# A Mamba block with a mixture of experts: other places for ScalarE's pieces, a stacked float32r projection of dt, four gate product buffers, softplus's last sum on GpSimd

## The diff under test

The stack of rows that `x_proj` yields is now 64 rows of two parts, each with 16 rows of B, 8 of dt and 8 of dt again; the second part becomes the rounding error of the first. The projection of dt multiplies this stack by weights laid out to match (rounded, remainder, rounded), in one float32r matmul for each half of the channels where a float32 matmul over 8 rows stood. C moves to rows 64 to 79. ScalarE gets slots of its own for pieces that so far used TensorE's, and many slots of all engines move, the GLU among them: TensorE from 31 to 33, VectorE from 33 to 35. The gate products `hg` have four buffers in place of two. GpSimd does both sums of softplus in a row, and VectorE only the product with `xc`, in slot 41 in place of 44.

```diff
     BC = 2 * N
-    STACK = 3 * BC
+    PART = N + 2 * R
+    STACK = 2 * PART
     PAIRS = E * F // P
-    assert PAIRS == N and STACK == 3 * E and T * P == L and L == 512
-    AT = {"yT": 5, "m": 10, "glu": 31, "fin": 34, "xT": 7, "logits": 19, "conv0": 13, "conv1": 16, "xdbl": 22,
-          "dt": 25, "z0": 40, "z1": 43, "gT": 28}
-    AT_ACT = {"xn": 4, "moe": 5, "exp": 28, "round": 29, "ln": 34, "residual": 40}
-    AT_DVE = {"yz": 4, "glu": 33, "fin": 36, "stats": 1, "xT": 10, "gates": 22, "xc0": 16, "xc1": 19, "bc": 26,
-              "z0": 41, "z1": 46, "dt": 44}
-    AT_POOL = {"norm": 1, "chosen": 24, "rest": 32, "sum": 36}
+    assert PAIRS == N and PART == BC and R + N < PART and T * P == L and L == 512
+    AT = {"yT": 5, "m": 11, "glu": 33, "fin": 36, "xT": 7, "logits": 17, "conv0": 13, "conv1": 16, "xdbl": 20,
+          "dt": 25, "z0": 38, "z1": 40, "gT": 29}
+    AT_ACT = {"yT": 5, "m": 11, "glu": 33, "xT": 7, "logits": 17, "conv0": 15, "conv1": 16, "xdbl": 21,
+          "dt": 25, "z0": 38, "z1": 40, "gT": 30, "xn": 4, "moe": 4, "exp": 28, "round": 29, "ln": 36,
+          "residual": 41}
+    AT_DVE = {"yz": 4, "glu": 35, "fin": 38, "stats": 3, "xT": 10, "gates": 22, "xc0": 16, "xc1": 21, "bc": 24,
+          "z0": 40, "z1": 41, "dt": 41}
+    AT_POOL = {"norm": 1, "chosen": 20, "rest": 31, "sum": 36}
     JOBS = {"yT": ["yT0", "yT1"], "m": ["m"], "glu": ["g1", "g0"], "fin": ["fin0", "fin1"], "xT": ["xnT", "xn2T"],
...
         win_tap = hC[:, 3].rearrange("p h (k d) -> p (h k) d", d=D)
-        dtw_pad = relu_s[:, 2, 0:H * (STACK + R)].rearrange("p (h c) -> p h c", h=H)
+        dtw_pad = relu_s[:, 2, 0:H * STACK].rearrange("p (h c) -> p h c", h=H)
...
         gw_t = sb("gw_t", [P, 2, D])
-        dtw_t = sb("dtw_t", [P, H, P])
-        xp_t = sb("xp_t", [P, H, STACK + R])
+        dtw_t = sb("dtw_t", [STACK, H, P], f32r)
+        xp_t = sb("xp_t", [P, H, STACK + N])
         diag_d = sb("diag_d", [P, H, P])
...
         rows = sb("rows", [P, L])
-        crow, dtr = rows[STACK - N:STACK], rows[STACK:STACK + R]
+        crow = rows[STACK:STACK + N]
         dexp = sb("dexp", [P, H, L])
...
         Gs = sb("Gs", [P, 2, 2, L])
-        hg = sb("hg", [P, 2, L])
+        hg = sb("hg", [P, 4, L])
...
                 pool.wait_ge(rounded_ready, s.b + 1)
-                nc.gpsimd.tensor_tensor(drest[:], dexp[:], drest[:], ALU.subtract).then_inc(rest_ready, 1)
+                nc.gpsimd.tensor_tensor(drest[:], dexp[:], drest[:], ALU.subtract)
...
                 pool.wait_ge(ln_ready, s.b + 1)
-                nc.gpsimd.tensor_tensor(dln[:], dln[:], drelu[:], ALU.add).then_inc(sum_ready, 1)
+                nc.gpsimd.tensor_tensor(dln[:], dln[:], drelu[:], ALU.add)
+                nc.gpsimd.drain()
+                nc.gpsimd.tensor_tensor(dt[:, s.par], dln[:], drest[:], ALU.add).then_inc(dt_ready, 1)
...
                 if reused:
-                    pool.wait_ge(moe_done, n - 2)
-                nc.gpsimd.tensor_tensor(hg[:, i % 2], relu_s[:, i % 4], Gs[:, i // 2 % 2, i % 2],
+                    pool.wait_ge(moe_done, n - 4)
+                nc.gpsimd.tensor_tensor(hg[:, i % 4], relu_s[:, i % 4], Gs[:, i // 2 % 2, i % 2],
                                         ALU.mult).then_inc(hg_ready, 1)
...
                 act.wait_ge(c_stored, 16 * s.b + 16)
-                to_sbuf(rows[2 * BC:STACK + R], ps[2 * BC:STACK + R, RING + k]).then_inc(dtr_ready, 1)
+                to_sbuf(crow, ps[STACK:STACK + N, RING + k]).then_inc(crow_ready, 1)
...
             to_sbuf(gw_t[:], ps[:, 5, 0:2 * P].rearrange("p (h m) -> p h m", h=2))
-            to_sbuf(dtw_t[STACK:STACK + R], ps[STACK:STACK + R, 5, 2 * P:4 * P].rearrange("p (h m) -> p h m", h=H))
+            to_sbuf(dtw_t[:], ps[0:STACK, 5, 2 * P:4 * P].rearrange("p (h m) -> p h m", h=H))
             act.wait_ge(prep_pe, 5)
             xp_ps = ps[:, 6, 0:H * (R + BC)].rearrange("p (h c) -> p h c", h=H)
-            for k in range(3):
-                to_sbuf(xp_t[:, :, k * BC:(k + 1) * BC], xp_ps[:, :, R:R + BC])
-            to_sbuf(xp_t[:, :, STACK:STACK + R], xp_ps[:, :, 0:R])
+            for k in range(2):
+                to_sbuf(xp_t[:, :, k * PART:k * PART + N], xp_ps[:, :, R:R + N])
+                for at in (k * PART + N, k * PART + N + R):
+                    to_sbuf(xp_t[:, :, at:at + R], xp_ps[:, :, 0:R])
+            to_sbuf(xp_t[:, :, STACK:STACK + N], xp_ps[:, :, R + N:R + BC])
             to_sbuf(sel_t[:, 0], ps[:, 6, P:P + E]).then_inc(split_hi, 1)
...
                         back_moe(before(s))
-                    if at == AT["yT"]:
+                    if at == AT_ACT["yT"]:
                         back_yT(stage, s)
-                    if at == AT["m"]:
+                    if at == AT_ACT["m"]:
                         back_gelu(stage, s)
-                    if at == AT["glu"]:
+                    if at == AT_ACT["glu"]:
                         back_glu(stage, s)
...
                         front_xn(after(s))
-                    if at == AT["xT"]:
+                    if at == AT_ACT["xT"]:
                         front_xT(stage, s, after(s))
-                    if at == AT["logits"]:
+                    if at == AT_ACT["logits"]:
                         front_logits(stage, s)
                     for part in range(CONVS):
-                        if at == AT[f"conv{part}"]:
+                        if at == AT_ACT[f"conv{part}"]:
                             front_conv(stage, s, part)
-                    if at == AT["xdbl"]:
+                    if at == AT_ACT["xdbl"]:
                         front_xdbl(stage, s, after(s))
-                    if at == AT["dt"]:
+                    if at == AT_ACT["dt"]:
                         front_dt(stage, s)
...
                 dve.wait_ge(hi_ready, s.b + 1)
-                dve.wait_ge(dtr_ready, s.b + 1)
+                dve.wait_ge(crow_ready, s.b + 1)
                 k, _ = ring(stage, now, "xdbl")
-                nc.vector.tensor_tensor(bc2[BC:2 * BC, s.par], ps[BC:2 * BC, RING + k], bc2[BC:2 * BC, s.par],
+                nc.vector.tensor_tensor(bc2[PART:, s.par], ps[PART:STACK, RING + k], bc2[PART:, s.par],
                                         ALU.subtract).then_inc(emptied[k], 1)
...
-                dve.wait_ge(sum_ready, s.b + 1)
-                dve.wait_ge(rest_ready, s.b + 1)
-                nc.vector.tensor_tensor(dt[:, s.par], dln[:], drest[:], ALU.add).then_inc(dt_ready, 1)
-                nc.vector.drain()
+                dve.wait_ge(dt_ready, s.b + 1)
                 nc.vector.tensor_tensor(dtu[:, s.par], dt[:, s.par], xc[:], ALU.mult).then_inc(dtu_ready, 1)
...
             dve.wait_ge(w_in, 16 * LOADS)
-            nc.vector.tensor_copy(dtw_pad[:, :, STACK:], dtw[:]).then_inc(pads_ready, 1)
+            nc.vector.tensor_copy(dtw_pad[:, :, N:N + R].bitcast(f32r), dtw[:])
+            nc.vector.tensor_copy(dtw_pad[:, :, PART + N:PART + N + R].bitcast(f32r), dtw[:])
+            nc.vector.drain()
+            nc.vector.tensor_tensor(dtw_pad[:, :, N + R:PART], dtw[:], dtw_pad[:, :, N:N + R],
+                                    ALU.subtract).then_inc(pads_ready, 1)
             nc.vector.tensor_scalar(cb_half[:], cb[:], 0.5, None, ALU.mult)
...
                 for hh in range(H):
-                    last = nc.tensor.matmul(ps[0:STACK + R, RING + k], xp_t[:, hh], xc[:, hh], start=(hh == 0),
+                    last = nc.tensor.matmul(ps[0:STACK + N, RING + k], xp_t[:, hh], xc[:, hh], start=(hh == 0),
                                             stop=(hh == H - 1))
...
             def front_dt(stage, now, s):
-                pe.wait_ge(dtr_ready, s.b + 1)
+                wait_emptied(pe, stage, now, "xdbl")
                 for hh in range(H):
                     k = take(stage, now, f"dt{hh}")
-                    nc.tensor.matmul(ps[:, RING + k], dtw_t[STACK:STACK + R, hh], dtr,
+                    nc.tensor.matmul(ps[:, RING + k], dtw_t[:, hh], bc2[:, s.par],
                                      start=True, stop=True).then_inc(filled[k], 1)
...
                 pe.wait_ge(hg_ready, s.b * N + i + 1)
-                nc.tensor.matmul(ps[:, MOE], val_sb[:, i], hg[:, i % 2], start=(i == 0),
+                nc.tensor.matmul(ps[:, MOE], val_sb[:, i], hg[:, i % 4], start=(i == 0),
                                  stop=(i == N - 1)).then_inc(moe_done, 1)
```

More of the change, by code:

```diff
@@ L207, in mamba_moe @@
         scan_done, hc_ready, y_done, moe_done = sem("scan_done"), sem("hc_ready"), sem("y_done"), sem("moe_done")
-        rounded_ready, rest_ready, sum_ready = sem("rounded_ready"), sem("rest_ready"), sem("sum_ready")
+        rounded_ready = sem("rounded_ready")
         shift_ready = sem("shift_ready")
         mv_ready, rstd_ready, xn_ready, xres_ready = sem("mv_ready"), sem("rstd_ready"), sem("xn_ready"), sem("xres_ready")
-        gtop_ready, conv_ready, hi_ready, dtr_ready = sem("gtop_ready"), sem("conv_ready"), sem("hi_ready"), sem("dtr_ready")
```

(11 more changed lines are left out.)

## The computation

```python
xz = xn @ in_proj_w.T
xp, z = (xz[..., :D_INNER], xz[..., D_INNER:])
xc = silu(conv1d_causal(xp, conv_w) + conv_b)
x_dbl = xc @ x_proj_w.T
dt, Bm, Cm = x_dbl[..., :8], x_dbl[..., 8:24], x_dbl[..., 24:40]
dt = softplus(dt @ dt_proj_w.T + dt_proj_b)
h = exp(dt * A) * h + (dt * xc) * Bm        # along the 512 tokens, for 16 states
y = (sum over states of h * Cm) + xc * D
y = y * silu(z)
m = gelu(y @ out_proj_w.T)
g = m @ glu_w.T + glu_b
mamba = g[..., :128] * sigmoid(g[..., 128:]) + skip
scores = relu(einsum(x, keys)) * gate_of_the_top_4_experts
moe = einsum(scores, values)
out = x + mamba + moe
```

## Baseline

| what | value |
|---|---|
| time, median of 3 runs | 1405.47 us (1404.55 to 1410.39) |
| the profiled execution | 1404.63 us, span 1402.9 us |
| TensorE matmuls busy | 1160.4 us, 83% |
| VectorE busy | 1093.4 us, 78% |
| GpSimd busy | 1056.3 us, 75% |
| ScalarE busy | 906.8 us, 65% |
| chain that ended last | PE 38%, DVE 27%, issue 14%, ACT 11%, DVEq 6% |

### One profiled run, no edit

How to read it: one execution, slowest core, us unless ns; L and a number is a source line. 1 busy time by engine, 2 the same in 40 slices (tenths; PEclk the granted TensorE clock), 3 DMA queues, 4 the chain that set the end, 5 groups by cost and what they waited for, 6 DMA issues and landing times.

```text
span 1402.9 us, 18302 instructions
## 1 busy us (share of the span) xinstructions
PE 1160.4 (83%) x5331; PEld 786.5 (56%) x5331; DVE 1093.4 (78%) x1100; ACT 906.8 (65%) x1468; POOL 1056.3 (75%) x713
## 2 busy tenths in 40 slices
PE   5487988879898897988879888797988979888786
PEld 4364655556565564655556565565745646555554
DVE  4588868698687977868688686987869778696995
ACT  4656766566667656776666766666766567766563
POOL 1578778687787877778778786867878777787795
PEclk9699989899899999989899998999989999899999
DMA  3334234334333423333333333333324343333341
GB/s 93 91 93 130 92 107 121 93 105 121 107 95 100 123 92 122 103 99 115 104 108 102 111 105 93 116 110 107 107 83 127 91 119 108 101 112 107 98 150 45
DMA packets 78327, 147.45 MB, mean 105 GB/s; under 512 B 9466, under 2 KB 27842, under 8 KB 78274
## 3 DMA queue, kind: packets, MB, share of 16 engines
q1 hardware_dynamic: 78274, 146.92, 35.3%
HBM read 141.12 MB, written 5.77 MB: 105 GB/s over the span
## 4 chain that ended last, share of the span: by engine, by line
PE 38%; DVE 27%; issue 14%; ACT 11%; DVEq 6%; ACTq 2%; POOL 1%; DMA 0%; POOLq 0%; SPq 0%
DVE h L861 16%; PE ps L876 9%; PE ps L916 7%; PE ps L1006 6%; PE ps L889 5%; DVE ps L852 5%; DVEq L736 4%; PE ps L1015 3%; PE ps L947 3%; DVE ps L855 3%; ACT relu_s L656 2%; ACT dA L598 2%; PE ps L963 2%; PE ps L970 2%; ACT xres L466 2%
## 5 line engine op out<-in xcount | busy, mean ns | idle before, releaser
L438 POOL TENSOR_TENSOR hC<-h,Cs 128x1024 f32<-128x1024 f32 x256 | 607.7, 2374 | 188.1 <-DVE h L861 143.6
L861 DVE TENSOR_TENSOR_SCAN h<-dA,ps 128x1024 f32<-128x1024 f32 x256 | 584.5, 2283 | 23.0 <-ACT dA L598 3.0
L598 ACT ACTIVATE dA<-dt,a_neg 128x511 f32<-128x511 f32 x512 | 340.6, 715 | 133.8 <-DVE h L861 88.1
L390 POOL TENSOR_TENSOR hg<-relu_s,Gs 128x512 f32<-128x512 f32 x256 | 327.4, 1279 | 86.3 <-PE ps L1006 83.4
L876 PEld LDWEIGHTS ps<-ident,hC 128*128 128x128 f32 x2062 | 261.2, 150 | 77.0 <-issue 51.0
L876 PE MATMUL ps<-ident,hC 128*128 128x128 f32 x2062 | 291.4, 288 | 11.2 <-DVE hC L772 7.0
L1006 PE MATMUL ps<-hg,val_sb 128*128 128x512 f32 x512 | 298.9, 669 | 0.0
L1015 PE MATMUL ps<-bc,pick_b 96*128 96x512 f32 x256 | 186.7, 729 | 135.4 <-DVE h L861 133.8
L889 PE MATMUL ps<-xnT,key_t 128*128 128x512 f32 x768 | 259.4, 449 | 0.0
L656 ACT ACTIVATE relu_s<-ps 128x512 f32<-128x512 f32 x256 | 151.6, 592 | 166.7 <-PE ps L889 166.4
L1015 PEld LDWEIGHTS ps<-bc,pick_b 96*128 96x128 f32 x256 | 53.1, 207 | 272.0 <-DVE h L861 243.1
(11 more groups left out here) (113 smaller groups left out, 1174.7 us busy)
## 6 DMA issues: line engine op xcount, KB each, us to landing
Cs<-c_rows SPq DMA_DIRECT2D x128, 512.0 KB, 3.7
Gs<-g_rows SPq DMA_DIRECT2D x256, 256.0 KB, 4.1
xt<-in_L_attn_x_dram SPq DMA_DIRECT2D x16, 256.0 KB, 3.8
out_dram<-outb SPq DMA_DIRECT2D x16, 256.0 KB, 3.8
g_rows<-gT SPq DMA_DIRECT2D x16, 64.0 KB, 1.6
c_rows<-rows SPq DMA_DIRECT2D x16, 32.0 KB, 1.6
hC<-in_L_attn_in_proj_w_dram SPq DMA_DIRECT2D x1, 256.0 KB, 3.0
hC<-n_L_attn_out_proj_w_dram SPq DMA_DIRECT2D x1, 128.0 KB
```

Of the source, the lines that this page charges most:

```text
L390: nc.gpsimd.tensor_tensor(hg[:, i % 2], relu_s[:, i % 4], Gs[:, i // 2 % 2, i % 2], ALU.mult).then_inc(hg_ready, 1)
L438: nc.gpsimd.tensor_tensor(hC[:, i % 4], h[:, i % 2], c_row, ALU.mult).then_inc(hc_ready, 1)
L598: last = nc.scalar.activation(dA[:, i % 2, hh, 1:L], dt[:, s.par, hh, 1:L], ACT.Exp, scale=a_neg[:, hh, i:i + 1])
L861: nc.vector.tensor_tensor_scan(h[:, i % 2].rearrange("p h t -> p (h t)"), dA[:, i % 2].rearrange("p h t -> p (h t)"), ps[:, low:low + 2].r ...
```

## Forecast, written ahead of the run

No engine was full; short waits between VectorE's scans set the pace. Terms of 4.3 + 2.3 + 1.2 = 7.8 us a sequence, of which 5.6 us kept (90 us in all), gave 1315 us, range 1265 to 1380 us.

## Measured

Change in run time: -8.4%.

The changed kernel takes 1290.78 us (median; 1284.08 to 1292.1) against 1406.63 us for the kernel before: a ratio of 0.9164, with a 95% interval of 0.9126 to 0.9202. It is faster by 115.85 us, or 7.2 us for each of 16 sequences.

What follows compares the result with a forecast made beforehand.

Steps and rivals of the forecast that it cites:

- The projection of dt: On TensorE: float32r passes in place of four float32 passes free 2.8 us, enough to remove a 2.28 us VectorE stop.
- The GLU's place: Head of state 11: with VectorE's GLU job behind the scan, scan 11 begins 4.3 us earlier in each sequence.
- VectorE's 2.28 us stop: VectorE's second largest stop, one state before state 11; predicted to go with the shorter projection, counted as 2.3 us a sequence.
- estimated 0.62 us: TensorE's two float32r passes for dt, estimated from three such passes of the same 512 columns taking 0.93 us.
- The 3.44 us: The time the float32 projection of dt was said to hold TensorE, in four passes.
- VectorE's 1.20 us sum: VectorE loses its sum of dt, counted as 1.2 us a sequence; GpSimd gets a third softplus operation of about 2.37 us.
- The four buffers: Gate product buffers: four remove much of GpSimd's 83.4 us of waits on TensorE, so it should carry the added softplus operation.
- What was given back: Part of the gain not kept: GpSimd's back-to-back sums precede a gate and scan 14's product; TensorE paces the convolutions.
- 5.6 of 7.8 us: Gain kept per sequence, 90 us in all, out of the summed 4.3 + 2.3 + 1.2 us, or 125 us in 16 sequences.
- The predicted bad case: GpSimd's back-to-back sums and ScalarE's pieces waiting in order stop scans for over 7.8 us: about 1425 us, chance slower 0.08.

## Review

### Why the prediction was right in time and direction, and wrong in several of its steps

1315 us was predicted, 1265 to 1380, and 1290.78 us measured, against 1406.63 us before.

**Main cause.** The gain comes from the new slots, not from the new operations: the kernel before with all new slots and nothing else took 1265.5 us, 143.7 us less than before. Two slots were priced alone, and the larger price is that of VectorE's remainder of B and dt (`bc`). Put back from slot 24 (ahead of the product) to slot 26 (behind the scan), it alone made that kernel 1349.0 us, 83.5 us slower. In slot 26 TensorE stops for 2.2 to 2.5 us for this 0.68 us operation, its granted clock then falls from 1.00 to 0.50, and the matmuls behind it, the copies out of PSUM and the products of the next states all come late. Stop and fall stand together in all 15 sequences after the first in each of the three profiled kernels with the late slot; in the five with the early slot there is neither at this place. How the 83.5 us divide between the stop and the clock was not tried. The Trainium skill states for this clock that "the default state is throttled, and activity releases the throttle" (TensorE: Matmul & The Clock Gate, Part 1); the traces agree, with 1.00 before the stop and 0.50 behind it.

**The GLU's place: right mechanism, size off.** The prediction took 4.3 us a sequence for moving VectorE's GLU job behind the scan of state 11. With the GLU and the final sum back at their old slots the changed kernel took 1327.4 us, 36.6 us more, or 2.4 us in each of 15 turns. The stop itself was sized rightly (from scan 10 to scan 11 it took 4.32 us more), but 2.32 us of it were given back from scan 12 to scan 13, where VectorE waits for ScalarE at the `sz` job. Moving these two alone on the kernel before gained 35.7 us.

**The projection of dt: this step failed.** The prediction said that float32r passes free 2.8 us and so remove VectorE's 2.28 us stop, at 2.3 us a sequence. With the float32 projection put back the changed kernel took 1297.4 us, 6.6 us more in all or 0.4 us a sequence. With the slots alone and four float32 passes the stop was gone, and the passes took 1.98 us; the two float32r passes took 0.98 us and not the estimated 0.62 us, so they free 1.0 us. The 3.44 us had been read as the price of float32; it was the longest of 16 projections (2.56 us in the mean), and over 40% of it was the low clock behind the wait for the remainder. The row itself carried the clue: 2.38 us of idle time on that remainder stood beside it.

**VectorE's 1.20 us sum: this step failed.** The sum went to GpSimd, but the product dt*u grew from a mean of 1.23 us to 2.37 us, and VectorE's busy time only went from 1093.4 to 1089.6 us. GpSimd, behind with its two sums, now works through the state products while VectorE multiplies two operands from SBUF:

```profile
735.27 2.36 POOL L443 TENSOR_TENSOR hC<-h,Cs 128x1024 f32<-128x1024 f32 x1
736.25 2.47 DVE L741 TENSOR_TENSOR dtu<-dt,xc 128x1024 f32<-128x1024 f32 x1
737.59 2.27 POOL L395 TENSOR_TENSOR hg<-relu_s,Gs 128x512 f32<-128x512 f32 x1
```

The gate product behind is stretched too: it takes 2.27 us where its median is 1.28 us. The Trainium skill states that a VectorE instruction with two SBUF inputs contends with a GpSimd instruction that reads SBUF (SBUF — State Buffer, Who interferes with whom); this trace agrees, with 2.47 us in the overlap. In the kernel before GpSimd waited for this product, which took 1.23 us.

**The four buffers: not what removed the waits.** The prediction counted on them against the 83.4 us that GpSimd's gate products waited for TensorE. With the slots alone and two buffers these products stood only 0.2 us; with the remainder back in slot 26 they waited 70.7 us again. So these waits, too, hung on the remainder's slot.

**What was given back: the reason failed.** The prediction kept 5.6 of 7.8 us a sequence because of GpSimd's back-to-back sums and TensorE's pace around the convolutions. Around the convolutions, where it saw little to gain, nothing was gained: from scan 4 to scan 8 a sequence takes 20.73 us and took 20.39 us before. The loss lay elsewhere: the 64-row stack that the float32r projection brought with it also serves the spread of B, 256 times. With that spread padded to 96 rows the changed kernel took 1257.4 us, 33.4 us less, with the sums still on GpSimd. The predicted bad case, sums on GpSimd that stop the scans, did not come: from scan 13 to scan 14 it takes 6.59 us and took 5.31 us before, but with the slots alone and the last sum on VectorE it takes 6.65 us, so the sum is not what lengthened it, and the two steps behind run at 3.75 us. The Trainium skill states that changing the tiling mode drains TensorE, and counts a contraction of at most 64 rows as twofold row tiling (TensorEngine Tiling (Array Packing), Key Properties and When to Use Tiling). The trace fits it: the weight load of the 64-row matmul stood 0.76 us in issue and the next one could not run ahead, against 0.24 us with 96 rows. That the mode is the reason is only read from the page; the runs show the rows and their price.

So it was luck that the 5.6 us kept, and the sum of 7.8 us ahead of them, stood near the measured 7.2 us: misses cancelled. The slots were worth more, since the remainder's, the largest, stood in the sum only as a 2.28 us stop that was put down to float32; the new operations were worth less than nothing until the rows were padded. With 96 rows all new operations together took 1257.4 us against 1265.5 us with the slots alone, but the intervals of the two ratios overlap (0.8904 to 0.894 and 0.8931 to 0.9004), so a gain from them is not shown. The GpSimd sum and the four buffers were not tried one by one, nor the slots other than those of the remainder and of the GLU with its final sum. The remainder's slot was priced with the float32 projection only.

### What to carry to other kernels

When a matmul row looks long, read the idle time and the granted clock just ahead of it before pricing its passes: here a stop that a small job on another engine caused nearly doubled the projection behind it (3.78 against 1.98 us), and moving that job added no work. The slot with the largest price found was that of a 0.68 us operation for which TensorE stood still. Compare the rows of a stack before shrinking it: fewer weight rows between full-height matmuls made TensorE slower here.

### What the runs showed of the hardware that was not expected

A 64-row weight load between 128-row matmuls did not run ahead of its matmul and cost 0.28 us a time (1.37 against 1.09 us), which 32 rows of zeros took away. Stops of TensorE of 2.2 to 2.5 us were followed by several microseconds at a granted clock of 0.50, in each of 15 sequences of three kernels. A product of two SBUF operands on VectorE took 2.47 us beside GpSimd's products and 1.23 us while GpSimd waited.
